# A transformer block on one core: Q, K and V from three fp32r terms in place of one fp32 product

## The chip, the core and the metric

The kernel runs on one core of one Trainium2 chip. The metric is the device time in microseconds (us) of one execution; three runs of the kernel before took 2234.7, 2240.11 and 2238.15 us, median 2238.15. A further execution was profiled; it took 2240.41 us, with a span of 2238.5 us between its first and last instruction.

## The reference

It is one conditioned transformer block on x of shape (4, 1024, 512), with 16 heads of 32 and an MLP of 2048:

```
mod = silu(c) @ ada_w.T + ada_b                     # six vectors per batch
h   = layernorm(x) * (1 + scale_msa) + shift_msa
q, k, v = split(h @ qkv_w.T + qkv_b)
a   = softmax(where(mask, q @ k.T * HD**-0.5, -1e9)) @ v
x   = x + gate_msa * (a @ proj_w.T + proj_b)
h   = layernorm(x) * (1 + scale_mlp) + shift_mlp
x   = x + gate_mlp * (gelu(h @ fc1_w.T + fc1_b) @ fc2_w.T + fc2_b)
```

All inputs are fp32.

## The kernel before

The work is cut into 16 steps, n = 4b + g: batch b (0 to 3) and group g (0 to 3) of four heads. A step has a **score stage** of 32 tiles (scores of 128 queries against 1024 keys; VectorE takes the row maximum, L1135, ScalarE the exponential and its sum, L852) and a **key stage** of 32 tiles (the same scores transposed, exponential on ScalarE, L866, and the product with V on TensorE, L1421). The four steps of batch 0 are "lone" (`m is None`). From step 4 on, each step also carries one quarter (index m) of the MLP of the batch before: fc1 with GELU between the projection and the scores, fc2 as fillers between the score tiles. The four quarters of the last batch's MLP run alone at the end.

*How products are made.* fc1 and fc2 use operands split into an fp32r rounding ("high", a cast) and the remainder ("low", a subtraction on GpSimd), and add three fp32r products: low weight with high input, high with high, high weight with low input (L1237, L1258). Q, K and V use plain fp32 matmuls on `h1` and `w_qkv` (L1264, L1271). A fp32 matmul leaves two records in the trace, an fp32r one a single record.

*Order around Q, K and V in a step with an MLP part.* At the end of the key stage TensorE computes half 0 of the next step's Q (L1512) and the last product with V; VectorE turns that into `attn_ch` (L1172). The next step begins with Q half 1 and both halves of K (L1330 to L1336); VectorE adds bias and mask (L1048), ScalarE casts (L808, L813), GpSimd makes the low parts (L618, L623), and SP copies them into the stacked operands `q_st` and `k_st` (L418, 24 DMAs). TensorE meanwhile transposes V (L1346), projects the previous group (L1301; VectorE adds the result, L1035), and does fc1 (L1241), eight tiles i. Each tile passes ScalarE's GELU (L747), VectorE's cast `u_high` (L1023) and GpSimd's `u_low` (L605), through a ring of four buffers; `u_high` of the first tile waits for the stacked operands. The first eight fillers of the score stage are the V pieces of the next step, the other 24 the fc2 terms.

*Special steps.* In steps 4, 8 and 12 (`ln2`) the last projection and the second layernorm of the finished batch stand between Q half 1 and K; its chain goes over VectorE (L1035, L953), ScalarE (L730, L701), GpSimd (L612). In steps 3, 7 and 11 (`ln1`) the input of the next batch is normalised, transposed and scaled into `h1` (L691, `norm_evacuate`): even tiles by ScalarE, odd ones by VectorE, in steps 7 and 11 between the fc1 tiles, in step 3 ahead of the scores. In steps 7, 11 and 15 (`fin`) GpSimd finishes a batch (L639).

*Weights.* SP loads fc1 and fc2 weights in turn into `w_raw`, each as soon as the previous split is done (L441, L445). The fc1 cast `fc1_high` (L1011) runs on VectorE in the middle of the key stage (L1158), its subtraction `split_low` (L592) right after; the fc2 cast (L765) is one ScalarE instruction of 2048 columns before score tile 2 (L846). The QKV weights of the next step are loaded behind the K stack (L524), and VectorE scales the Q part (L994).

VectorE, ScalarE, GpSimd, TensorE and SP each run their own program in the order written; semaphores tie them together.

## Time and profile before

| | |
|---|---|
| median of three runs | 2238.15 us |
| profiled execution, its own time | 2240.41 us |
| its span | 2238.5 us |
| instructions | 24630 |
| TensorE busy | 94% |
| VectorE / ScalarE / GpSimd busy | 53% / 63% / 26% |
| mean granted TensorE clock | 0.977 of full speed |

Busy time of an engine is the time in which it executes an instruction; TensorE's matmuls are pipelined, so a matmul's own duration is longer than its place in a row of matmuls, and the pace is read from the length of the whole row. The chain of waits follows the work that ended last back to the beginning. In a timeline, the bracket at the end of a line gives the idle time of the engine before it and what ended it; "x4" are four instructions run together, with their joint length.

### The profile page before, as it was taken

The numbers are of one execution on the slowest core, as the hardware profiler recorded it, in microseconds if no ns is written. First come the engines' busy times: TensorE is split into PE (matmuls) and PEld (weight loads), VectorE is DVE, ScalarE is ACT, GpSimd is POOL, SyncE is SP. The second block draws the span as 40 slices with busy tenths as digits, with TensorE's granted clock in tenths as the row PEclk, the third lists the DMA queues.
The fourth block names the chain that finished last, engine by engine and source line by source line (L and its number), as shares of the span: only waits on it lengthen the run. The fifth ranks groups of instructions, "written<-read, shape, count | busy, mean of one in ns | idle before, by whom it ended". The sixth has DMA issues, their size and how long they took to land.

```text
span 2238.5 us, 24630 instructions
## 1 busy us (share of the span) xinstructions
PE 2112.1 (94%) x8800; PEld 1255.8 (56%) x8800; DVE 1175.9 (53%) x1670; ACT 1415.2 (63%) x1994; POOL 576.6 (26%) x433
## 2 busy tenths in 40 slices
PE   7899988999999999999999999999999999997998
PEld 5444435365564746556374565736556474655777
DVE  4747638374372736658263464847527262564324
ACT  3688888588384766868557384868828476485111
POOL 1301100170212213433120311156121121344432
PEclk9989999999999999999999999999999999999999
DMA  4803110341303014161320303145030300412111
GB/s 159 245 16 77 40 39 1 117 124 58 71 26 89 24 40 118 39 189 48 94 58 21 73 22 92 67 116 158 21 71 25 89 23 25 132 39 80 38 57 37
DMA packets 56577, 160.02 MB, mean 71 GB/s; under 512 B 8451, under 2 KB 11027, under 8 KB 51619
## 3 DMA queue, kind: packets, MB, share of 16 engines
q1 hardware_dynamic: 56486, 158.82, 24.5%
q8 instruction: 56, 0.92, 0.2%
q14 instruction: 35, 0.29, 0.0%
HBM read 92.64 MB, written 14.70 MB: 48 GB/s over the span
## 4 chain that ended last, share of the span: by engine, by line
PE 75%; DVE 11%; ACT 9%; issue 4%; POOL 1%; DMA 0%; SPq 0%; ACTq 0%; DVEq 0%
PE tail L1278 12%; PE tail L1241 12%; PE tail L1421 11%; PE pair L1497 11%; PE pair L1271 7%; PE pair L1483 7%; DVE neg_max L1135 7%; PE pair L1241 4%; ACT probs L866 3%; PE pair L1301 3%; ACT pair L852 3%; PE tail L1264 2%; DVE attn_acc L1035 1%; POOL h_lo L612 1%; ACT x_next L730 1%
## 5 line engine op out<-in xcount | busy, mean ns | idle before, releaser
L1135 DVE TENSOR_REDUCE neg_max<-pair 128x1 f32<-128x1024 f32 x512 | 610.7, 1219 | 55.0 <-PE pair L1483 42.3
L852 ACT ACTIVATE pair<-pair,neg_max 128x1024 f32<-128x1024 f32 x512 | 557.3, 1089 | 120.4 <-DVE neg_max L1135 110.4
L866 ACT ACTIVATE probs<-pair 128x1024 f32<-128x1024 f32 x512 | 492.7, 1022 | 84.9 <-PE pair L1497 45.8
L1483 PE MATMUL pair<-k_st,q_st 97*128 97x512 f32 x896 | 334.8, 456 | 27.5 <-ACT pair L852 21.5
L1497 PE MATMUL pair<-q_st,k_st 99*128 99x512 f32 x896 | 287.6, 441 | 16.7 <-ACT probs L866 16.1
L1421 PE MATMUL tail<-probs,v_tok 128*32 128x512 f32 x2048 | 276.2, 618 | 2.3 <-ACT probs L866 2.3
L1497 PEld LDWEIGHTS pair<-q_st,k_st 99*128 99x128 f32 x896 | 154.1, 196 | 210.2 <-ACT probs L866 148.2
L597 POOL TENSOR_TENSOR w_lo<-w_raw,w_hi 128x512 fp32r<-128x512 f32 x112 | 140.0, 1282 | 467.1 <-DVE fc_bias L1017 413.6
L1483 PEld LDWEIGHTS pair<-k_st,q_st 97*128 97x128 f32 x896 | 165.8, 192 | 145.3 <-ACT pair L852 81.2
L605 POOL TENSOR_TENSOR u_lo<-u_full,u_hi 128x512 fp32r<-128x512 f32 x128 | 168.0, 1319 | 219.1 <-DVE u_hi L1023 219.1
L1023 DVE CAST u_hi<-u_full 128x512 fp32r<-128x512 f32 x128 | 77.4, 611 | 273.2 <-ACT u_full L747 227.8
L1172 DVE TENSOR_TENSOR attn_ch<-tail,den_bc 128x512 f32<-128x512 f32 x32 | 22.1, 692 | 341.6 <-PE tail L1421 340.6
L1271 PE MATMUL pair<-h,w_qkv 128*128 128x512 f32 x416 | 187.3, 603 | 2.4 <-DVE w_qkv L998 2.4
L747 ACT ACTIVATE u_full<-tail,fc_bias 128x512 f32<-128x512 f32 x96 | 66.1, 689 | 190.8 <-PE tail L1241 190.6
L1271 PEld LDWEIGHTS pair<-h,w_qkv 128*128 128x128 f32 x416 | 77.6, 191 | 111.2 <-issue 103.6
L1264 PE MATMUL tail<-h,w_qkv 128*128 128x512 f32 x256 | 129.7, 591 | 0.0
L618 POOL TENSOR_TENSOR q_lo<-qf,q_hi 128x1024 fp32r<-128x1024 f32 x16 | 37.6, 2353 | 328.8 <-ACT q_hi L808 328.6
L1241 PE MATMUL tail<-h_hi,w_lo 128*128 128x512 f32 x384 | 110.1, 408 | 6.9 <-ACT h_hi L738 6.9
L1040 DVE TENSOR_TENSOR mlp_acc<-tail,mlp_acc 128x512 f32<-128x512 f32 x128 | 87.6, 684 | 52.0 <-PE tail L1278 51.6
L1241 PE MATMUL tail<-h_lo,w_hi 128*128 128x512 f32 x384 | 105.8, 397 | 2.8 <-POOL h_lo L612 2.8
L1241 PE MATMUL tail<-h_hi,w_hi 128*128 128x512 f32 x384 | 105.9, 397 | 0.0
L1278 PE MATMUL tail<-w_hi,u_lo 128*128 128x512 f32 x384 | 105.6, 397 | 0.0
(136 smaller groups left out, 2675.5 us busy)
## 6 DMA issues: line engine op xcount, KB each, us to landing
w_raw<-in_wfc SPq DMA_DIRECT2D x16, 1026.0 KB, 5.1
w_raw<-in_wfc SPq DMA_DIRECT2D x16, 1024.0 KB, 4.9
q_st<-q_hi SPq DMA_DIRECT2D x112, 128.0 KB, 2.4
k_st<-k_hi SPq DMA_DIRECT2D x112, 128.0 KB, 2.4
w_qkv<-in_wqkv SPq DMA_DIRECT2D x17, 769.5 KB, 4.4
x_next<-in_x SPq DMA_DIRECT2D x4, 2048.0 KB, 8.6
attn_acc<-in_x SPq DMA_DIRECT2D x4, 2048.0 KB, 10.1
mlp_acc<-in_fc_b SPq DMA_DIRECT2D x4, 2048.0 KB, 16.5
```

The lines of the kernel that those rows point to most:

```text
L597: done = nc.gpsimd.tensor_tensor(lo[:, cols], w_raw[:, cols], hi[:, cols].bitcast(F32), ALU.subtract)
L605: nc.gpsimd.tensor_tensor(u_lo[:, j, cols], u_full[:, i % 4, :], u_hi[:, j, cols].bitcast(F32), ALU.subtract).then_inc(u_ready, 1)
L852: nc.scalar.activation(dst[:, :], dst[:, :], ACT.Exp, bias=neg_max[:, t:t + 1], accum_out=den[:, t:t + 1]).then_inc(exp_done, 1)
L866: nc.scalar.activation(probs[:, (kt % 2) * HG + h, :], place(units, "key", j)[:, :], ACT.Exp).then_inc(exp_done, 1)
L1135: nc.vector.tensor_reduce(neg_max[:, t:t + 1], place(units, "score", t)[:, :], AX_X, ALU.max, negate=True).then_inc(neg_max_ready, 1)
L1241: last = nc.tensor.matmul(dst, w[:, (k * JT + j) * P:(k * JT + j + 1) * P], h[:, k, half * N:(half + 1) * N], start=a == 0 and k == 0, sto ...
L1264: last = nc.tensor.matmul(tail_place(place), w_qkv[:, (2 * KT + k) * P:(2 * KT + k + 1) * P], h1[:, k, half * N:(half + 1) * N], start=k = ...
L1271: last = nc.tensor.matmul(dst, w_qkv[:, (i * KT + k) * P:(i * KT + k + 1) * P], h1[:, k, half * N:(half + 1) * N], start=k == 0, stop=k == ...
L1278: last = nc.tensor.matmul(tail[:, half * N:(half + 1) * N], u[:, j, tt * P:(tt + 1) * P], w[:, j * C:(j + 1) * C], start=term == 0 and j = ...
L1421: last = nc.tensor.matmul(tail[h * HD:(h + 1) * HD, half * N:(half + 1) * N], v_tok[:, kt, h * HD:(h + 1) * HD], probs[:, (kt % 2) * HG + ...
L1483: last = nc.tensor.matmul(dst[:, half * N:(half + 1) * N], stacks(n)[0][0:MAX_ROW, h, qt * P:(qt + 1) * P], stacks(n)[1][0:MAX_ROW, h, hal ...
L1497: last = nc.tensor.matmul(dst[:, half * N:(half + 1) * N], stacks(n)[1][0:MAX_ROW + 2, h, kt * P:(kt + 1) * P], stacks(n)[0][0:MAX_ROW + 2 ...
```

## The change

1. **Three terms.** Input and weights of Q, K and V are held as high and low parts (`h1_hi`, `h1_lo`, `qkv_hi`, `qkv_lo`), and each fp32 matmul of 128 x 128 x 512 becomes three fp32r matmuls (`three_terms`).
2. **Splitting the weights.** VectorE scales, copies the biases and casts (`qkv_high`, three casts of 512 columns), GpSimd subtracts (`qkv_low`, three instructions). With an MLP part this happens inside fc1, after its tile 2; in the lone steps in the key stage for the step after next, and for step 1 at the start of step 0, whose scores now wait for it.
3. **Splitting the input.** The scaled tile goes back into `x_next`. Even tiles are cast by ScalarE and subtracted by GpSimd; odd tiles are cast and subtracted by VectorE (`odd_high`).
4. **fc weights where they land.** `w_in` shares its memory with `w_lo`, so the low part is written over the raw weights. The fc2 weights come in four chunks, each loaded when fc1 has used that chunk for the last time; VectorE casts two of them after its GELU casts of tiles 5 and 6, ScalarE two before score tiles 0 and 2. The fc1 weights are loaded when fc2 is done.
5. **Shared memory.** `w_hi` shares memory with `den_bc` and `den_row`; so `fc1_high` moves behind the last `attn_ch` product of the step. `attn_ch` shares with half of the GELU ring and with `gate1` and `row2`, so `gate1` is loaded in every step (L451), not once per batch. The fc1 weights are laid out tile by tile, so that fc1 and the chunks free them in order.
6. **Order.** In a step's SP program the loads now come as: Q and K stacks, QKV weights, attn_acc, w_proj, fc2 chunks, gate1, the max rows and denominators, fc1 weights. The fc2 terms of the first two token tiles are paired, so that the terms with low weights come two slots later. At the start the QKV weights are loaded between the first two ada matrices.

The diff, cut to its core:

```
-FC2_HIGH_AT = 2
+FC2_CHUNK_AT = {0: 2, 2: 3}
+FC2_ON_DVE = 2
+QKV_SPLIT_AFTER = 2
...
-        slots = list(enumerate(values + [("fc2", tt, term) for tt in range(TT) for term in range(3)]))
+        paired = [("fc2", tt, term) for terms in ((0, 1), (2,)) for tt in range(2) for term in terms]
+        slots = list(enumerate(values + paired + [("fc2", tt, term) for tt in range(2, TT) for term in range(3)]))
...
+        (w_hi,), (den_bc, den_row) = in_turn(
+            [("w_hi", [P, FC1_W], F32R)],
+            [("den_bc", [P, S], F32), ("den_row", [2 * HG, S], F32R)],
+        )
...
+        (w_lo,), (w_in,), (gate_bias, gate_rows) = in_turn(
+            [("w_lo", [P, FC1_W], F32R)],
+            [("w_in", [P, FC1_W + JT], F32)],
...
+        (qkv_lo,), (qkv_in,) = in_turn([("qkv_lo", [P, QKV_W], F32R)], [("qkv_in", [P, QKV_W + 3], F32)])
...
+        (u_23,), (attn_ch,), (gate1, row2) = in_turn(
+            [("u_23", [P, 2, N], F32)],
+            [("attn_ch", [P, S], F32)],
+            [("gate1", [P, C], F32), ("row2", [P, C], F32)],
+        )
...
             def load_fc2(m, g):
...
-                sp.wait_ge(w_ready, 2 * m + 1)
-                sp.dma_start(w_raw[:, 0:FC2_W], at(wfc2, g)).then_inc(raw_loaded, 16)
...
+                for c in range(JT):
+                    sp.wait_ge(fc1_full, JT * HALVES * m + JT + c + 1)
+                    sp.dma_start(w_in[:, c * C:(c + 1) * C], at(wfc2, g)[:, c * C:(c + 1) * C]).then_inc(chunk_loaded[c], 16)
+
+            def load_fc1(m, g):
+
+                sp.wait_ge(fc2_full, TT * m)
+                sp.dma_start(w_in[:, :], at(wfc1, g)).then_inc(raw_loaded, 16)
...
+            def qkv_low(n):
+
+                pool.wait_ge(qkv_hi_ready, n + 1)
+                for c in range(3):
+                    cols = slice(c * N, (c + 1) * N)
+                    done = nc.gpsimd.tensor_tensor(qkv_lo[:, cols], qkv_in[:, cols], qkv_hi[:, cols].bitcast(F32), ALU.subtract)
+                done.then_inc(qkv_ready, 1)
...
+                    for i in range(JT * HALVES):
+                        u_low(m, (i,))
+                        if ln1 is not None and i >= 2 and i % 2 == 0:
+                            norm_low(0, ln1, (i - 2,))
+                        if more and i == QKV_SPLIT_AFTER + 1:
+                            qkv_low(n + 1)
...
-            def fc2_high(m, alone=False):
-
-                act.wait_ge(raw_loaded, 32 * m + 32)
-                nc.scalar.activation(fc_weights(1, alone)[0][:, :], w_raw[:, 0:FC2_W], ACT.Copy).then_inc(w_hi_ready, 1)
+            def fc2_high(m, c, alone=False):
+
+                hi, _, raw = fc_weights(1, alone)
+                cols = slice(c * N, (c + 1) * N)
+                act.wait_ge(chunk_loaded[c], 16 * (m + 1))
+                nc.scalar.activation(hi[:, cols], raw[:, cols], ACT.Copy).then_inc(w_hi_late, 1)
...
+            def odd_high(which, b, tiles):
+
+                for t in tiles:
+                    dve.wait_ge(norm_t[which], TT * b + t + 1)
+                    norm_evacuate(False, which, b, t)
+                    dve.wait_ge(odd_out[which], TT // 2 * b + t // 2 + 1)
+                    nc.vector.tensor_copy(highs[which][:, :, t * P:(t + 1) * P],
+                                          x_next[:, t, :].rearrange("p (k c) -> p k c", c=P)).then_inc(odd_split[which], 1)
+                    if which == 0:
+                        cols = slice(t * P, (t + 1) * P)
+                        dve.wait_ge(odd_split[0], TT // 2 * b + t // 2 + 1)
+                        nc.vector.tensor_tensor(h1_lo[:, :, cols], x_next[:, t, :].rearrange("p (k c) -> p k c", c=P),
+                                                h1_hi[:, :, cols].bitcast(F32), ALU.subtract).then_inc(odd_low_ready, 1)
...
+
+            def qkv_high(n):
 
                 dve.wait_ge(wqkv_loaded, 16 * n + 16)
-                for cols in (slice(0, KT * P), slice(QKV_W, QKV_W + 1)):
-                    nc.vector.tensor_scalar(w_qkv[:, cols], w_qkv[:, cols], SCALE, None, ALU.mult).then_inc(wq_scaled, 1)
+                nc.vector.tensor_scalar(qkv_in[:, 0:KT * P], qkv_in[:, 0:KT * P], SCALE, None, ALU.mult).then_inc(wq_scaled, 1)
+                nc.vector.tensor_scalar(qkv_bias[:, 0:1], qkv_in[:, QKV_W:QKV_W + 1], SCALE, None, ALU.mult)
+                nc.vector.tensor_copy(qkv_bias[:, 1:3], qkv_in[:, QKV_W + 1:QKV_W + 3])
+                for c in (1, 2, 0):
+                    if c == 0:
+                        dve.wait_ge(wq_scaled, n + 1)
+                    cols = slice(c * N, (c + 1) * N)
+                    done = nc.vector.tensor_copy(qkv_hi[:, cols], qkv_in[:, cols])
+                done.then_inc(qkv_hi_ready, 1)
...
+            def u_high(m, n, ln1=None, more=False, alone=False):
                 for i in range(JT * HALVES):
                     j, half = i % JT, i // JT
                     dve.wait_ge(gelu_ready, JT * HALVES * m + i + 1)
-                    nc.vector.tensor_copy(u_hi[:, j, half * N:(half + 1) * N], u_full[:, i % 4, :]).then_inc(u_hi_ready, 1)
+                    nc.vector.tensor_copy(u_hi[:, j, half * N:(half + 1) * N], u_full(i)).then_inc(u_hi_ready, 1)
                     if ln1 is not None and i >= 2 and i % 2 == 0:
-                        evacuate1(ln1, i - 1)
+                        odd_high(0, ln1, (i - 1,))
+                    if more and i == QKV_SPLIT_AFTER:
+                        qkv_high(n + 1)
+                    c = i - (1 if alone else JT + 1)
+                    if 0 <= c < FC2_ON_DVE:
+                        fc2_high(m, c, alone)
                 if ln1 is not None:
-                    evacuate1(ln1, TT - 1)
+                    odd_high(0, ln1, (TT - 1,))
...
-                if m is not None:
-                    fc1_high(m + 1)
-                elif n < G - 1:
-                    scale_q_weights(n + 2)
-                else:
-                    fc1_high(0)
+                if m is None and n < G - 1:
+                    qkv_high(n + 2)
                 if known(n, 0):
                     variance1(1)
                 if known(n, 1):
...
+                if m is not None or n == G - 1:
+                    dve.wait_ge(attn_ready, HALVES * (n + 1))
+                    fc1_high(m + 1 if m is not None else 0)
...
+            def three_terms(dst, i, half, k):
+
+                cols = slice((i * KT + k) * P, (i * KT + k + 1) * P)
+                w_low = qkv_lo[:, cols]
+                for a, (w, h) in enumerate(((w_low, h1_hi), (qkv_hi[:, cols], h1_hi), (qkv_hi[:, cols], h1_lo))):
+                    last = nc.tensor.matmul(dst, w, h[:, k, half * N:(half + 1) * N],
+                                            start=k == 0 and a == 0, stop=k == KT - 1 and a == 2)
+                return last
+
...
-                    pe.wait_ge(wqkv_loaded, 16 * (n + 1))
-                last = nc.tensor.matmul(tail_place(place), w_qkv[:, (2 * KT + k) * P:(2 * KT + k + 1) * P],
-                                        h1[:, k, half * N:(half + 1) * N], start=k == 0, stop=k == KT - 1)
+                    pe.wait_ge(qkv_ready, n + 1)
+                last = three_terms(tail_place(place), 2, half, k)
...
-                last = nc.tensor.matmul(dst, w_qkv[:, (i * KT + k) * P:(i * KT + k + 1) * P],
-                                        h1[:, k, half * N:(half + 1) * N], start=k == 0, stop=k == KT - 1)
+                last = three_terms(dst, i, half, k)
...
+                            if ln1 is not None and part == 0:
+                                pe.wait_ge(low_ready[0], TT // 2 * ln1 + TT // 4 * (i + 1))
+                                pe.wait_ge(odd_low_ready, TT // 2 * ln1 + TT // 4 * (i + 1))
...
-                        pe.wait_ge(wq_scaled, 2 * n + 4)
+                        pe.wait_ge(qkv_ready, n + 2)
```

## Rows read from the trace of the kernel before

**Rows 1.** page part 1, whole span: busy us (share) xinstructions
```profile
PE 2112.1 (94%) x8800; PEld 1255.8 (56%) x8800; DVE 1175.9 (53%) x1670; ACT 1415.2 (63%) x1994; POOL 576.6 (26%) x433
```

**Rows 2.** chain that ended last, its longest pieces: start us, us, engine tile line, records
```profile
36.18 15.62 PE pair L1271 x32
51.80 6.88 PE tail L1264 x16
561.90 3.63 PE pair L1271 x8
567.39 10.50 PE pair L1271 x24
586.55 22.41 PE tail L1241 x96
```

**Rows 3.** the same chain inside step 5's score stage
```profile
620.09 0.86 PE tail L1264 x2
```

**Rows 4.** window, score stage of step 1: us, busy of PE, PEld, DVE, ACT, POOL
```profile
158.00:200.00 42.00, 40.65 (x126) 22.05 (x125) 39.42 (x43) 34.85 (x58) 6.79 (x4) 1.00 0.35 76
```

**Rows 5.** timeline of DVE, key stage of step 5: start us, us, line
```profile
671.72 1.42 DVE L1016 CAST w_hi<-w_raw 128x512 fp32r<-128x512 f32 x4
673.06 0.16 DVE L1017 COPY fc_bias<-w_raw 128x4 f32<-128x4 f32 x1
```

**Rows 6.** timelines of DVE and POOL, fc1 of step 4
```profile
467.31 3.64 DVE L1023 CAST u_hi<-u_full 128x512 fp32r<-128x512 f32 x4 [8.11 <-DMA k_st<-k_lo]
467.82 8.40 POOL L605 TENSOR_TENSOR u_lo<-u_full,u_hi 128x512 fp32r<-128x512 f32 x6 [3.72 <-DVE u_hi L1023]
```

**Rows 7.** timeline of DVE, start of step 5
```profile
574.49 0.75 DVE L1048 SCALAR_TENSOR_TENSOR kf<-pair,w_qkv,mask_u 128x512 f32<-128x512 f32 x1 [2.68 <-PE pair L1271]
```

**Rows 8.** timeline of DVE, step 4
```profile
432.88 0.75 DVE L1048 SCALAR_TENSOR_TENSOR qf<-pair,w_qkv,mask_u 128x512 f32<-128x512 f32 x1 [2.25 <-PE pair L1271]
433.81 1.48 DVE L1035 TENSOR_TENSOR attn_acc<-pair,attn_acc 128x512 f32<-128x512 f32 x2 [0.18 <-PE pair L1301]
478.49 4.63 DVE L1135 TENSOR_REDUCE neg_max<-pair 128x1 f32<-128x1024 f32 x4
```

**Rows 9.** timeline of DVE and window of fc1, step 7
```profile
830.73 0.75 DVE L1048 SCALAR_TENSOR_TENSOR qf<-pair,w_qkv,mask_u 128x512 f32<-128x512 f32 x1 [2.25 <-PE pair L1271]
...
851.10:874.50 23.40, 21.71 (x110) 17.65 (x109) 8.84 (x25) 11.65 (x24) 10.34 (x8) 1.00 0.18 49
```

**Rows 10.** timeline of DVE, behind step 15
```profile
2025.79 1.48 DVE L1035 TENSOR_TENSOR attn_acc<-pair,attn_acc 128x512 f32<-128x512 f32 x2 [0.56 <-PE pair L1301]
```

**Rows 11.** groups by line: busy us, mean ns | idle before
```profile
L597 POOL TENSOR_TENSOR w_lo<-w_raw,w_hi 128x512 fp32r<-128x512 f32 x112 | 140.0, 1282 | 467.1 <-DVE fc_bias L1017 413.6 <-ACT w_hi L768 53.2
L1190 DVE TENSOR_TENSOR mlp_acc<-mlp_acc,row 128x512 f32<-128x512 f32 x8 | 5.5, 692 | 0.3
L738 ACT ACTIVATE h_hi<-x_next 128x512 fp32r<-128x512 f32 x16 | 10.1, 630 | 0.5
```

**Rows 12.** timeline of ACT, score stage of step 5
```profile
613.54 1.90 ACT L768 ACTIVATE w_hi<-w_raw 128x2048 fp32r<-128x2048 f32 x1
```

**Rows 13.** windows of 1 us in fc1 of step 4, last figures DMA share and GB/s
```profile
475.00:476.00 1.00, 1.00 (x6) 0.82 (x5) 0.65 (x1) 0.32 (x1) 1.00 (x1) 1.00 1.02 387
476.00:477.00 1.00, 1.00 (x6) 0.77 (x6) 0.50 (x1) 0.00 (x0) 0.64 (x2) 1.00 0.53 201
```

**Rows 14.** timeline of DVE, start of step 3
```profile
332.37 5.20 DVE L703 TENSOR_SCALAR h<-pair,mod 128x128 f32<-128x128 f32 x16 [2.50 <-PE pair L1228]
```

**Rows 15.** timeline of DVE and PE, start of step 0
```profile
68.14 0.47 DVE L998 TENSOR_SCALAR w_qkv<-w_qkv 128x512 f32<-128x512 f32 x2
68.86 0.70 PE L1483 MATMUL pair<-k_st,q_st 97*128 97x512 f32 x2 [1.37 <-DVE w_qkv L998]
```

**Rows 16.** windows, score to key stage of step 0
```profile
104.00:108.00 4.00, 0.00 (x0) 0.00 (x0) 3.97 (x4) 0.49 (x1) 2.09 (x2) 0.54 0.78 178
108.00:112.00 4.00, 2.58 (x5) 1.18 (x5) 2.58 (x3) 2.97 (x6) 0.00 (x0) 0.50 0.00 0
```

More of the change, by code:

```diff
@@ L313, in block_kernel @@
         raw_loaded = sem("raw_loaded")
+        chunk_loaded = [sem(f"fc2_chunk_loaded{c}") for c in range(JT)]
         w_hi_ready = sem("w_hi_ready")
+        w_hi_late = sem("w_hi_late")
         w_ready = sem("w_ready")
@@ L362, in fc_weights, with u_full @@
         def fc_weights(part, alone):
-            return (w2_hi, w2_lo) if part and alone else (w_hi, w_lo)
+            return (w2_hi, w2_lo, w2_in) if part and alone else (w_hi, w_lo, w_in)
+        def u_full(i):
+            return (u_01, u_23)[i % 4 // 2][:, i % 2, :]
+        highs, lows = (h1_hi, h2_hi), (h1_lo, h2_lo)
+        spare_row = k_st[:, 0, 0:C].bitcast(F32)
         def place(units, what, i):
@@ L651, in step @@
             def step(n, g, m, b, ln1=None, ln2=None, fin=None):
+                more = not (known(b, B - 1) and known(g, G - 1))
                 if m is not None or known(n, 0):
@@ L786, in _ @@
             set_mask_rows(0)
-            for t in range(0, TT, 2):
-                evacuate(0, 0, t)
+            even_high(0, 0, range(0, TT, 2))
             def lone_start(n, ln1):
```

345 lines of the change are left out of this document (189 added, 156 removed).

## The prediction

> **What bounds the kernel now.** I read the engine shares first [rows 1]: TensorE is busy 94% of the span, VectorE 53%, ScalarE 63%. That would make every saved TensorE microsecond a saved microsecond, so the next view is the chain of waits [rows 2]. In an inner step (5, 6, 9, 10, 13, 14) it runs through TensorE without a break from the end of the key stage through Q, K, the projection and fc1. The eight records of Q half 0 take 3.63 us, the 24 of Q half 1 and K take 10.50 us. An fp32 matmul leaves two records, so one costs 0.875 to 0.907 us. The 96 fp32r matmuls of fc1 take 22.41 us, 0.2334 us each; three terms in place of one fp32 matmul are 0.70 us. That is the prize: about 0.18 us for each of 384 matmuls, some 69 us if all of them stood on the path.
>
> They don't. In the score stage a V piece takes 0.86 us [rows 3], but there VectorE's maxima and ScalarE's exponentials keep nearly the same pace: in the score stage of step 1 VectorE is busy 39.42 of 42 us [rows 4]. So I go stage by stage and ask what ends last there.
>
> **The change part by part.** Step numbers are n of the code. The sum is made against the profiled execution (2240.4 us; span 2238.5); the median of the three runs shown is 2238.15, and I carry the difference over to it.
>
> *Q half 0*, end of steps 3 to 14: 12 terms at 0.2334 are 2.80 us in place of 3.63. ScalarE's last exponentials are done by then. 12 x 0.83 = 10.0 us less.
>
> *Q half 1 and K*: 36 terms, 8.40 us in place of 10.50 [rows 2]. At the seven boundaries before steps 5, 6, 9, 10, 13, 14 and 15 nothing else ends later: 7 x 2.1 = 14.7 us less. Before steps 4, 8, 12 the path is VectorE's second layernorm, before steps 7 and 11 it is VectorE's variances; there I count nothing.
>
> *fc1 weights split late.* Their high parts share memory with the softmax denominators, so VectorE's four casts move from the middle of the key stage, where they hid, to behind the last attention product, ahead of the Q masks. There they took 1.42 + 0.16 us [rows 5] with GpSimd idle. In their new place GpSimd subtracts chunk by chunk right behind them. Four casts beside a running GpSimd took 3.64 us, 0.91 each, while GpSimd's own went on [rows 6]. I take 3.64 + 0.16 = 3.8 us; ends 1.6 and 5.7. For inner steps this is hidden: VectorE waits 2.68 us before a K mask [rows 7]. In steps 4, 8, 12 it waits 2.25 us before the second Q mask and 0.5 in its additions [rows 8]: 3.8 - 2.75 = 1.0 us late. Steps 7 and 11 have the same 2.25 us [rows 9], and then variances without a gap: 1.55 us late. At the end of step 15 there is no Q; VectorE waits 0.56 us [rows 10]: 3.2 us late.
>
> The Trainium skill, SBUF — State Buffer, "Two separate sides", says that such a cast and a GpSimd instruction lock each other out for the whole instruction. By that rule a cast would cost 0.43 plus GpSimd's 1.28 [rows 11], 1.7 us; the row has 0.91 on average. What follows by the full lock is the second rival.
>
> *The V pieces and the fc2 weights.* Four tiles of V are 0.16 us shorter each (0.64), and ScalarE's 1.90 us cast of fc2 weights [rows 12] becomes two of 0.63 [rows 11], 0.64 less. From the first exponential to the first fc2 product that is 1.28 us. Against it, VectorE now has two fc2 casts and the QKV split between its GELU casts; GpSimd is then busy nearly throughout, so I let the last two casts be 0.48 us slower each and the first maximum 0.96 us late. Six inner steps: 6 x (0.96 - 1.28) = 1.9 us less. Were VectorE not late: 7.7 less.
>
> *fc2 chunks in steps 4, 8, 12.* They are loaded only when fc1 has used each chunk of w_in, on the queue behind the 2 MB of attn_acc. The transfers now run at 387 GB/s until about 476.6 us [rows 13]; 256 KB more is 0.7 us, with the 1.0 us shift 478.3. Then VectorE does four casts, 3.64 us: first maximum at 481.9 in place of 478.49 [rows 8], 3.4 late, less 1.28: 3 x 2.1 = 6.4 us more. Ends, against today: 1.3 less each if the chunks are in time, 7 more each if every cast waits for a whole GpSimd instruction.
>
> *The h1 split.* Every odd tile now gets a cast and a subtraction on VectorE behind its evacuation. A subtraction of this size is 0.69 us [rows 11], the cast 0.91 [rows 6]. In step 3 the whole of it stands before the first maximum: VectorE's 5.20 us [rows 14] grow by 4 x 1.6 = 6.4 us (4.5 to 10), and the stage behind is VectorE's, so 6.4 us more. In steps 7 and 11 it is spread over fc1: 4 x 1.6, the QKV split 3.3 (scaling 0.47, two small copies, three casts), two fc2 casts 1.8, eight GELU casts slower by 0.48: 15.3 us more work, against 23.4 - 8.84 = 14.6 us of idle [rows 9]. The last tile's 1.6 us can't hide, and the work clumps behind the last GELUs; I take 3.5 us (1 to 8). With the 1.55 us above, less 1.28: 2 x 3.8 = 7.5 us more. The even tiles' casts on ScalarE (0.63) fit between GELUs.
>
> *Start.* Q, K, V of step 0 take 15.62 + 6.88 us from 36.18 [rows 2]. Q half 1 now waits for VectorE's split, until 36.2 + 6.4 = 42.6; 60 terms later it is 56.6, 2.1 us earlier than today. But the first scores of step 0, today at 68.86 behind a 0.47 us scaling, then wait for the QKV weights of step 1: on VectorE the scaling and three casts at the 0.36 us pitch of [rows 5], 1.6 us, on GpSimd three subtractions of 1.28 [rows 11, 15]. 1.6 + 3.85 - 0.47 - 2.1 = 2.9; with the hand-over 3.0 us more. The score stages of steps 0 to 2 give 0.5 us each back, VectorE being nearly full [rows 4]: 1.5 less.
>
> *Step 15*: 3.2 late, less 0.64 for ScalarE's cast (no V there): 2.6 more.
>
> *Counted at nothing*: twelve more loads of gate1 and the late fc1 load (cover: the key stage, over 20 us; without it 5 us a step); the chunks issued by SP, which has nothing urgent queued behind them; GpSimd's QKV subtractions (cover: GELU's ring of four); in the last four MLPs, the fc1 split between the fc2 additions (cover: 22 us of fc2; without it 3.8 us each, three times).
>
> Sum: -10.0 - 14.7 - 1.9 + 6.4 + 6.4 + 7.5 + 3.0 - 1.5 + 2.6 = -2.2 us. **Forecast 2236 us**, no change that can be told.
>
> **Rivals.** *Costs hide* (faster). VectorE's casts run at the unhindered 0.36 to 0.43 us and chunks arrive in time. Then nothing is late before steps 4, 8, 12; V gives 1.28 in nine steps (11.5); steps 7 and 11 come out even; step 3 costs 4.5, the start 2.0, the lone steps give 3, step 15 costs 0.4. -24.7 - 11.5 + 4.5 + 2.0 - 3 + 0.4 = -32.3: 2206 us. For it: VectorE has over 40% idle; against: the 0.91 us casts were measured in just such a stretch.
>
> *VectorE and GpSimd block each other more* (slower). It decides from the point where a cast beside GpSimd costs 1.1 us rather than 0.91. At 1.7: steps 4, 8, 12 cost 5.1 more each, V 1.6 more in six steps, steps 7 and 11 some 10 more each, step 3 3.2, step 15 1.9: +50 us, 2286; half way, the likelier, 2261 us. For it: 15.3 us of work against 14.6 of idle, with no slack.
>
> *The clock* (slower). At the start of step 0's key stage TensorE stood idle for 4 us and then ran at a granted clock of 0.50, which is 1.2 GHz [rows 16]. Steps 3, 7 and 11 get new idle stretches of 4 to 6 us before the scores; at half the clock a score tile may take up to twice its 1.3 us (42 us for 32 tiles [rows 4]); two or three such tiles at three places: 10 us, 2246 us. TensorE: Matmul & The Clock Gate, "Why this matters for your kernels" in the Trainium skill, speaks against idle gaps between bursts for this reason; the row agrees.
>
> **How the numbers follow.** A measurement of this kernel tells 0.2% (4.5 us) from no change. Chances: my sum 0.45 (its own range 2226 to 2246), costs hide 0.27, blocking 0.20, clock 0.08. The sum's case is two fifths faster by over 0.2%, two fifths within, one fifth slower. Faster: 0.18 + 0.27 = 0.45; same 0.19; slower 0.08 + 0.20 + 0.08 = 0.36. The range, 2206 to 2266, reaches from the first rival's time to a little beyond the middle of the second.
>
> **What would show it.** Right: Q and K at 0.70 us per former matmul, inner steps 3 to 4 us shorter, steps 3, 7, 11 and 4, 8, 12 longer, the casts behind the last attention product near 0.9 us. Wrong: those casts at 0.4 us, or over 1.3; the first maximum of steps 7 and 11 not late, or over 8 us late; TensorE waiting in fc1; low clock after the new waits.

## The result and the profile after

The changed kernel takes 2265.81 us (median of four runs, 2259.11 to 2267.31) against 2239.04 for the kernel before (2234.7 to 2240.11): the ratio is 1.0125 [1.0107, 1.0143], **1.25% slower**. The profiled execution has a span of 2262.8 us. The forecast was 2236 us, no change.

Of the page of the changed kernel, the busy time of each engine, which answers to [rows 1], and the shares of the chain of waits, which the page of the kernel before has as in the second fence:

```profile
PE 2084.2 (92%) x9184; PEld 1347.1 (60%) x9184; DVE 1322.6 (58%) x1795; ACT 1411.3 (62%) x2024; POOL 678.7 (30%) x497
PE 65%; DVE 17%; ACT 9%; issue 5%; DMA 2%; POOL 1%; SPq 1%; DVEq 0%; ACTq 0%
```

```profile
PE 75%; DVE 11%; ACT 9%; issue 4%; POOL 1%; DMA 0%; SPq 0%; ACTq 0%; DVEq 0%
```

TensorE is busy 28 us less, not the 69 that the products alone would save (its other work takes longer where the clock is low, as shown below), and the span is 24 us longer. VectorE is busy 147 us more; its share of the chain has grown from 11% to 17%, and TensorE's has fallen from 75% to 65%.

The chain of waits in step 5, an inner step (start, duration, engine, tile, line, records), beside [rows 2]:

```profile
582.77 8.45 PE pair L1382 x36
594.00 5.87 PE pair L1425 x12
599.88 21.80 PE tail L1357 x96
```

The products do what they should: 36 terms of Q half 1 and K in 8.45 us, 0.235 us each, where the kernel before took 10.50. So where did it go? The length of each step, from the end of its predecessor's last product with V to the end of its own, worked out from the two traces:

| steps | before, us | after, us | change | my sum |
|---|---|---|---|---|
| 0 | 157.8 | 163.9 | +6.1 | +2.5 |
| 1, 2 | 171.2 | 170.9 | -0.3 | -1.0 |
| 3 | 100.2 | 104.0 | +3.8 | +5.6 |
| 4, 8, 12 | 413.5 | 429.6 | +16.2 | +3.9 |
| 7, 11 | 273.0 | 290.5 | +17.5 | +5.8 |
| 5, 6, 9, 10, 13, 14 | 778.9 | 758.4 | -20.5 | -19.5 |
| 15 and what is behind it | 343.9 | 345.4 | +1.5 | +0.5 |

Two groups of steps hold nearly all of the miss: 4, 8, 12 and 7, 11, 24 us together.

**Steps 7 and 11.** Timelines of VectorE, TensorE and GpSimd at the start of step 7 (start, duration, line, tile; in brackets the idle time before it and what ended it), beside [rows 9]:

```profile
836.25 3.64 DVE L1109 CAST w_hi<-w_in 128x512 fp32r<-128x512 f32 x4
839.81 1.26 DVE L1112 COPY fc_bias<-w_in 128x4 f32<-128x4 f32 x1
847.77 1.40 DVE L1155 SCALAR_TENSOR_TENSOR kf<-pair,qkv_bias,mask_u 128x512 f32<-128x512 f32 x2
853.07 0.69 DVE L1142 TENSOR_TENSOR attn_acc<-pair,attn_acc 128x512 f32<-128x512 f32 x1 [1.57 <-PE pair L1425]
...
850.96 7.32 PE L1425 MATMUL pair<-w_proj,attn_ch 128*128 128x512 f32 x12 [4.56 <-DVE attn_acc L1142]
...
836.76 5.69 POOL L648 TENSOR_TENSOR w_lo<-w_in,w_hi 128x512 fp32r<-128x512 f32 x4 [79.31 <-DVE w_hi L1109]
```

VectorE's four casts of the fc1 weights take 3.64 us, as I had it, but the copy of four columns behind them takes 1.26 us, not 0.16. The first K mask comes 12.4 us after the step's start (9.8 before), the projection's additions are late with it, TensorE waits 4.56 us for one of them, and fc1 begins at 22.4 us (18.5). That copy, over all its 16 executions (min/median/max in ns):

```profile
L1112 DVE COPY fc_bias<-w_in x16: 1227/1257/1262, 443.2 to 2205.1; 128x4 f32<-128x4 f32 x16
```

Further on in the same step, VectorE and GpSimd at the end of fc1:

```profile
877.77 1.67 DVE L1073 TENSOR_TENSOR h_lo<-x_next,h_hi 128x512 fp32r<-128x512 f32 x1
879.36 1.52 DVE L1125 CAST u_hi<-u 128x512 fp32r<-128x512 f32 x1
880.80 1.51 DVE L1119 CAST w_hi<-w_in 128x512 fp32r<-128x512 f32 x1
882.24 1.53 DVE L1125 CAST u_hi<-u 128x512 fp32r<-128x512 f32 x1
883.69 1.36 DVE L782 TENSOR_SCALAR x_next<-pair,mod 128x128 f32<-128x128 f32 x4
...
890.91 1.65 DVE L1073 TENSOR_TENSOR h_lo<-x_next,h_hi 128x512 fp32r<-128x512 f32 x1
892.48 8.42 DVE L1247 TENSOR_REDUCE neg_max<-pair 128x1 f32<-128x1024 f32 x7
...
878.85 1.75 POOL L660 TENSOR_TENSOR u_lo<-u,u_hi 128x512 fp32r<-128x512 f32 x1
880.55 1.48 POOL L667 TENSOR_TENSOR h_lo<-x_next,h_hi 128x512 fp32r<-128x512 f32 x1
882.00 1.49 POOL L660 TENSOR_TENSOR u_lo<-u,u_hi 128x512 fp32r<-128x512 f32 x1
```

The casts of `u_hi` and `w_hi` last 1.44 us from start to start, and GpSimd's subtractions beside them 1.45 to 1.70: the two engines go in step, one instruction each. The subtraction on VectorE takes 1.67 us (0.69 for the addition of this size in [rows 11]). The scaling out of PSUM (L782, four in 1.36 us) is not longer than in the kernel before. The first maximum stands at 892.48, 57.1 us after the step's start; it was 47.4 before. From VectorE's first GELU cast to there, beside the window of [rows 9] (columns: window, its length, busy us of PE, PEld, DVE, ACT and POOL with their counts, granted clock, DMA share, GB/s; so in all windows below):

```profile
863.20:892.48 29.28, 23.71 (x114) 19.39 (x113) 25.01 (x40) 14.74 (x29) 22.31 (x17) 0.93 0.22 73
```

VectorE is busy for 25.01 us of it, where it was 8.84 before: 16.2 us more. The stretch is 5.9 us longer and begins 3.8 us later in the step, which together are the 9.7 us.

**Steps 4, 8, 12.** Timelines of SP, VectorE and TensorE in step 4, beside [rows 8, 13]:

```profile
476.93 0.44 SPq L564 DMA_DIRECT2D attn_acc<-in_x  x1
480.13 8.49 SPq L472 DMA_DIRECT2D w_in<-in_wfc  x4
...
489.24 1.00 DVE L1119 CAST w_hi<-w_in 128x512 fp32r<-128x512 f32 x1 [2.90 <-DMA w_in<-in_wfc]
491.62 1.53 DVE L1119 CAST w_hi<-w_in 128x512 fp32r<-128x512 f32 x1
494.49 3.47 DVE L1247 TENSOR_REDUCE neg_max<-pair 128x1 f32<-128x1024 f32 x3
...
496.99 1.22 PE L1614 MATMUL pair<-k_st,q_st 97*128 97x512 f32 x2 [3.62 <-ACT pair L936]
```

SP issues attn_acc at 476.93 and the first fc2 chunk at 480.13, behind it; the chunk lands at 489.2, VectorE waits 2.90 us for it, then its two fc2 casts take 1.00 and 1.53 us with a GELU cast behind each, and the first maximum comes at 494.49, 6.3 us later in the step than in the kernel before. TensorE waits 3.62 us for ScalarE and comes back at half clock:

```profile
494.50:503.00 8.50, 6.01 (x15) 4.77 (x16) 6.39 (x7) 6.83 (x12) 8.36 (x7) 0.60 0.19 62
```

(The clock is 0.60 on average over these 8.5 us; in the trace the score pairs take 1.05 us in it and 0.63 behind it.)

**The clock** is lower on the whole, and not only there:

```profile
core 0: 2262.8 us, clock 0.956
```

0.956 in place of 0.977 is, in 2262.8 us, about 199 us at 1.2 GHz where the kernel before had 103. Part of it stands where nothing else had gone wrong. The same 10 us at the start of the key stage, in steps 5, 6, 9 and 10:

```profile
667.70:677.70 10.00, 7.72 (x35) 2.97 (x34) 2.23 (x8) 8.56 (x10) 0.00 (x0) 1.00 0.27 82
793.10:803.10 10.00, 8.53 (x25) 3.83 (x24) 2.20 (x8) 8.72 (x10) 0.00 (x0) 0.66 0.18 48
1209.90:1219.90 10.00, 7.67 (x35) 3.05 (x34) 2.29 (x9) 8.57 (x10) 0.00 (x0) 1.00 0.26 79
1335.40:1345.40 10.00, 8.53 (x26) 3.64 (x25) 2.19 (x8) 8.72 (x10) 0.00 (x0) 0.67 0.19 57
```

Steps 5 and 9 run at full clock; steps 6 and 10, in which TensorE's waits are the same until the clock falls (0.67, 0.5 and 0.18 us), at 0.66 and 0.67. In the kernel before all inner steps are 129.8 us long and at full clock; now they are 125.6 to 126.1 or, with the low stretch, 127.0.

### The profile page after: what moved, and what is told of

The parts are those of the page before. It is cut to its first block, busy times and chain, and to the rows that moved or that the text cites. A ratio compares the mean times of both kernels' runs of the same rounds, so it can differ in the third digit from the quotient of the medians.

```text
span 2262.8 us, 25892 instructions
## 1 busy us (share of the span) xinstructions
PE 2084.2 (92%) x9184; PEld 1347.1 (60%) x9184; DVE 1322.6 (58%) x1795; ACT 1411.3 (62%) x2024; POOL 678.7 (30%) x497
## 4 chain that ended last, share of the span: by engine, by line
PE 65%; DVE 17%; ACT 9%; issue 5%; DMA 2%; POOL 1%; SPq 1%; DVEq 0%; ACTq 0%
PE tail L1402 12%; PE tail L1549 11%; PE pair L1628 11%; PE tail L1357 10%; DVE neg_max L1247 7%; PE pair L1614 7%; PE pair L1382 4%; PE pair L1357 4%; ACT pair L936 3%; ACT probs L950 3%; PE pair L1425 2%; DVE attn_acc L1142 2%; DVE w_hi L1109 1%; PE tail L1382 1%; DMA w_in<-in_wfc 1%
## 5 line engine op out<-in xcount | busy, mean ns | idle before, releaser
L1247 DVE TENSOR_REDUCE neg_max<-pair 128x1 f32<-128x1024 f32 x512 | 606.8, 1218 | 47.4 <-PE pair L1614 44.4
L648 POOL TENSOR_TENSOR w_lo<-w_in,w_hi 128x512 fp32r<-128x512 f32 x128 | 171.3, 1361 | 826.1 <-DVE w_hi L1109 812.6
L660 POOL TENSOR_TENSOR u_lo<-u,u_hi 128x512 fp32r<-128x512 f32 x128 | 178.1, 1410 | 196.6 <-DVE u_hi L1125 196.6
L1125 DVE CAST u_hi<-u 128x512 fp32r<-128x512 f32 x128 | 97.5, 780 | 182.2 <-ACT u L828 103.8
L828 ACT ACTIVATE u<-tail,fc_bias 128x512 f32<-128x512 f32 x96 | 66.3, 690 | 180.8 <-PE tail L1357 178.5
L1402 PE MATMUL tail<-w_hi,u_hi 128*128 128x512 f32 x512 | 139.4, 394 | 7.6 <-DVE u_hi L1125 5.8
L1402 PE MATMUL tail<-w_hi,u_lo 128*128 128x512 f32 x512 | 139.6, 394 | 0.0
L1402 PE MATMUL tail<-w_lo,u_hi 128*128 128x512 f32 x512 | 138.7, 393 | 0.0
L1402 PEld LDWEIGHTS tail<-w_hi,u_hi 128*128 128x128 f32 x512 | 96.1, 189 | 32.5 <-issue 7.4
L1402 PEld LDWEIGHTS tail<-w_hi,u_lo 128*128 128x128 f32 x512 | 97.0, 190 | 22.6
L1402 PEld LDWEIGHTS tail<-w_lo,u_hi 128*128 128x128 f32 x512 | 96.5, 188 | 22.5
## 6 DMA issues: line engine op xcount, KB each, us to landing
attn_acc<-in_x SPq DMA_DIRECT2D x4, 2048.0 KB, 10.4
```

Source lines behind the costliest of these rows:

```text
L648: nc.gpsimd.tensor_tensor(lo[:, cols], raw[:, cols], hi[:, cols].bitcast(F32), ALU.subtract).then_inc(w_ready, 1)
L660: nc.gpsimd.tensor_tensor(u_lo[:, j, cols], u_full(i), u_hi[:, j, cols].bitcast(F32), ALU.subtract).then_inc(u_ready, 1)
L1125: nc.vector.tensor_copy(u_hi[:, j, half * N:(half + 1) * N], u_full(i)).then_inc(u_hi_ready, 1)
L1247: nc.vector.tensor_reduce(neg_max[:, t:t + 1], place(units, "score", t)[:, :], AX_X, ALU.max, negate=True).then_inc(neg_max_ready, 1)
L1402: last = nc.tensor.matmul(tail[:, half * N:(half + 1) * N], u[:, j, tt * P:(tt + 1) * P], w[:, j * C:(j + 1) * C], start=term == 0 and j = ...
```

## The experiments

Three theories. *Theory 1*: VectorE's queue, and in it the waiting for GpSimd. *Theory 2*: TensorE's clock. *Theory 3*: the late landing of the fc2 chunks. Each kernel below is the changed kernel with one edit; differences are between medians, against 2265.81, and the ratio is to the kernel before, run beside it. That kernel itself took 2232.0 to 2254.5 us in these runs, at granted clocks of 0.982 to 0.966. Taken by the ratios in place of the medians, the gains below come out 1 to 8 us larger; so a few us of any difference are not told.

**fc1 casts on ScalarE.** The edit, at the end of a step:

```diff
-                    dve.wait_ge(attn_ready, HALVES * (n + 1))
-                    fc1_high(m + 1 if m is not None else 0)
...
+                    act.wait_ge(attn_ready, HALVES * (n + 1))
+                    fc1_high(m + 1 if m is not None else 0)
...
+                nc.scalar.activation(fc1_bias[:, :], w_in[:, FC1_W:FC1_W + JT], ACT.Copy)
+                for c in range(FC1_W // N):
+                    cols = slice(c * N, (c + 1) * N)
+                    nc.scalar.activation(w_hi[:, cols], w_in[:, cols], ACT.Copy).then_inc(w_hi_ready, 1)
```

> The four high casts of the fc1 weights and the copy of the fc1 bias go from VectorE to ScalarE, at the same place behind the last attention product; nothing else changes. Theory 1 (VectorE's queue: these casts, 3.6 us, and the 1.2 us bias copy behind them stand ahead of the masks and the variances): the first K mask of steps 7 and 11 comes 2.5 to 5 us earlier and with it fc1 and the scores, 4 to 5 us each; the additions behind step 15 come 3.5 us earlier; the layernorm of steps 4, 8 and 12 comes 1.5 to 2 us earlier; inner steps stay as they are. Together 15 to 20 us less than the changed kernel: 2246 to 2251 us. Theory 2 (TensorE's clock after the new idle stretches carries the loss): under 5 us, since the first maxima of steps 4, 8, 12 still come late. Theory 3 (the landing of the fc2 chunks): nothing in steps 7 and 11.

Measured: 2243.17 us, ratio 1.0014 [0.9995, 1.0033], 22.6 us less. Timelines of ScalarE and VectorE at the same place of step 7:

```profile
829.83 0.20 ACT L859 ACTIVATE fc_bias<-w_in 128x4 f32<-128x4 f32 x1 [5.19 <-DVE attn_ch L1294]
829.94 2.18 ACT L862 ACTIVATE w_hi<-w_in 128x512 fp32r<-128x512 f32 x4
...
831.95 0.75 DVE L1166 SCALAR_TENSOR_TENSOR qf<-pair,qkv_bias,mask_u 128x512 f32<-128x512 f32 x1 [1.57 <-PE pair L1390]
838.09 1.40 DVE L1166 SCALAR_TENSOR_TENSOR kf<-pair,qkv_bias,mask_u 128x512 f32<-128x512 f32 x2
```

ScalarE takes 0.20 us for the bias and 2.18 for four casts with GpSimd running beside it. The K masks come at 9.1 us after the step's start (12.4 in the changed kernel), fc1 at 17.6 (22.4), and the part behind step 15 takes 215.7 us (219.1). Theory 1 holds, a little beyond its range.

**GpSimd behind the casts.** To tell the work from the waiting, VectorE keeps the casts and GpSimd is held back:

```diff
 def split_low(part, m, alone=False):
+    if part == 0 and not alone:
+        pool.wait_ge(w_hi_ready, (JT + FC2_ON_DVE) * m + JT)
     for c in range(JT):
```

> One wait is added to the changed kernel: in the steps, GpSimd begins to subtract the fc1 weights only when VectorE's four casts and the bias copy are all done; VectorE does the same work at the same place. If the 4.9 us there are the work itself, nothing is won: 2262 to 2268 us. If two thirds of them are VectorE waiting for GpSimd's instructions, the casts and the copy take 1.6 us (as they did in the kernel before, in the middle of the key stage), the first K mask of steps 7 and 11 comes 3 us earlier, the additions behind step 15 too, the layernorm of steps 4, 8, 12 1.5 to 2 us: 15 to 22 us less, close to the run with the casts on ScalarE, 2243 to 2251.

Measured: 2247.66 us, ratio 1.0023 [1.0006, 1.004], 18.1 us less, by a wait that is only added. Timelines of VectorE and GpSimd at the start of step 7, and the copy over all its executions:

```profile
832.82 1.44 DVE L1111 CAST w_hi<-w_in 128x512 fp32r<-128x512 f32 x4
834.16 0.16 DVE L1114 COPY fc_bias<-w_in 128x4 f32<-128x4 f32 x1
...
841.85 1.40 DVE L1157 SCALAR_TENSOR_TENSOR kf<-pair,qkv_bias,mask_u 128x512 f32<-128x512 f32 x2
...
834.49 5.08 POOL L648 TENSOR_TENSOR w_lo<-w_in,w_hi 128x512 fp32r<-128x512 f32 x4 [80.05 <-DVE fc_bias L1114]
```

```profile
L1114 DVE COPY fc_bias<-w_in x16: 160/164/1262, 441.6 to 2183.1; 128x4 f32<-128x4 f32 x16
```

The four casts take 1.44 us, not 3.64, the copy 0.16, not 1.26; the K masks come at 9.9. Nothing was taken from VectorE's work, so two thirds of those 4.9 us were waiting for GpSimd.

**fc2 chunks ahead of attn_acc.**

```diff
+                load_wproj(n, g)
+                load_fc2(m, g)
                 if ln2 is not None:
                     sp.wait_ge(x1_stored, 16 * b)
                     sp.dma_start(attn_acc[:, :, :], row_block(x, b)).then_inc(acc_loaded, 16)
-                load_wproj(n, g)
-                load_fc2(m, g)
```

> In steps 4, 8 and 12 SP issues w_proj and the four fc2 chunks ahead of the 2 MB of attn_acc rather than behind them. Theory 3: the first chunk lands 3 us behind the fc1 tile that frees it (6.6 us in the changed kernel), VectorE's idle 2.9 us before its first fc2 cast go, and the first maximum of these three steps comes 2.5 to 3 us earlier: 7 to 9 us less, about 2258. Theory 1: VectorE is then held by its own casts, 0 to 1.5 us a step, 2262 to 2266. Steps 7 and 11 unchanged by all.

Measured: 2249.63 us, ratio 1.0049 [1.0029, 1.0069], 16.2 us less. DMA issues of the same stretch of step 4 (KB each, median us from issue to landing), in the changed kernel and here, and VectorE's first fc2 cast and first maximum here:

```profile
w_in<-in_wfc SPq DMA_DIRECT2D x4, 256.0 KB, 6.0
```

```profile
w_in<-in_wfc SPq DMA_DIRECT2D x4, 256.0 KB, 3.0
```

```profile
486.41 1.51 DVE L1119 CAST w_hi<-w_in 128x512 fp32r<-128x512 f32 x1
492.13 5.73 DVE L1247 TENSOR_REDUCE neg_max<-pair 128x1 f32<-128x1024 f32 x5
```

The median time to landing is 3.0 us, not 6.0. The wait in front of the cast is gone, the first maximum comes at 53.0 us after the step's start (55.6), and TensorE's 8.5 us behind its third V piece are at full clock. Steps 4, 8 and 12 are 139.7, 139.7 and 139.8 us long, 10.4 less together in the profiles: a little over theory 3. The other 6 us of the difference of medians I can't place; step 0 and the inner steps scatter by a few us with their low stretches.

**Odd h1 tiles off VectorE.**

```diff
                     norm_evacuate(False, which, b, t)
+                    if which == 0 and not known(b, 0):
+                        continue
...
+                    if ln1 is not None and i % 2 == 0 and i >= 4:
+                        odd_cast(ln1, i - 3)
...
+                        if ln1 is not None and i >= 5 and i % 2:
+                            norm_low(0, ln1, (i - 4,))
```

> For the odd h1 tiles of steps 3, 7 and 11 VectorE keeps only the evacuation; the cast goes to ScalarE, the subtraction to GpSimd (the start stays as it is). Work alone (theory 1 without blocking): 4 x (0.43 + 0.69) = 4.5 us of VectorE's queue go in each of the three steps, and the first maximum comes at most 4.5 us earlier: 10 to 13 us less, 2253 to 2256. Work and blocking (theory 1 as seen in the trace, 1.5 and 1.65 us for such a cast and subtraction beside GpSimd): in steps 7 and 11 the first maximum comes 6 to 8 us earlier, in step 3 4 to 5: 16 to 20 us less, 2246 to 2250. Rival: GpSimd, with 16 subtractions of 1.3 us and three of the QKV weights in one fc1, becomes the bound; then TensorE waits in fc1 or before the first V piece, and steps 7 and 11 gain under 3 us.

Measured: 2256.22 us, ratio 1.0064 [1.0038, 1.009], 9.6 us less (13.7 by the ratios): about the size of the work alone. The end of fc1 on VectorE in step 7:

```profile
881.36 1.52 DVE L1143 CAST u_hi<-u 128x512 fp32r<-128x512 f32 x1 [1.17 <-ACT u L837]
884.08 1.47 DVE L1137 CAST w_hi<-w_in 128x512 fp32r<-128x512 f32 x1
889.63 1.23 DVE L1265 TENSOR_REDUCE neg_max<-pair 128x1 f32<-128x1024 f32 x1 [1.40 <-PE pair L1632]
```

Less came back than the trace's 1.5 and 1.65 us promised. The lines show two limits that stayed: the other casts still go in step with GpSimd, which now has four more subtractions, and in front of the first maximum VectorE now waits 1.40 us for TensorE's first score pair, which in the trace starts 0.1 us behind VectorE's last scaling out of PSUM. The first maximum of steps 7 and 11 is 3.0 and 4.2 us earlier, that of step 3 2.7.

**QKV casts on ScalarE.**

```diff
-                        qkv_high(n + 1)
+                        qkv_high(n + 1, casts=False)
...
+                    if more and i == QKV_SPLIT_AFTER + 1:
+                        qkv_casts(n + 1)
```

> The three casts of the QKV weights in steps 4 to 14 go from VectorE to ScalarE, behind its fourth GELU; the scaling stays on VectorE. Theory 1: in steps 7 and 11, where VectorE's work is packed up to the first maximum, 1.1 to 3 us less each; in steps 4, 8, 12 nothing, because VectorE waits 2.9 us for the first fc2 chunk behind them anyway; 2 to 6 us less in all, about 2261 us. Theory 2 and theory 3: no change. If ScalarE's GELUs came late by the casts instead, TensorE would wait in fc1 and the time would rise by up to 2 us a step.

Measured: 2259.46 us, ratio 1.008 [1.0058, 1.0102], 6.4 us less, but at another place than I had expected. Steps 7 and 11 stay as they were (144.5 and 145.3 us). In steps 4, 8 and 12 ScalarE waits for the QKV weights to land, its GELUs come late and fc1 ends 4.6 us later; yet the first maximum comes at 55.1 us (55.6), and steps 4 and 8 are 3.6 and 4.3 us shorter, step 12 2.1 longer. TensorE now waits 2.64 us in fc1 of step 4 and no longer behind the third V piece. The step lengths go with the low clock: 6.8 us in steps 4 and 8 where the changed kernel had 17.1, and 17.1 in step 12 where it had 6.8.

**Products that nobody reads, at the scores.** They write to PSUM that is free at that point and change no result:

```diff
+                if m is not None and ln1 is not None:
+                    for _ in range(20):
+                        nc.tensor.matmul(pair[2][:, 0:N], qkv_hi[:, 0:P], h2_hi[:, 0, 0:N], start=True, stop=True)
...
+                            if m is not None and t == 2 and (ln1 is not None or ln2 is not None):
+                                for _ in range(14):
+                                    nc.tensor.matmul(tail_place(1), qkv_hi[:, 0:P], h2_hi[:, 0, 0:N], start=True, stop=True)
```

> Products that nobody reads keep TensorE busy in the new idle stretches: 20 of 0.23 us before the scores of steps 7 and 11, and 14 behind the third V piece in steps 4, 7, 8, 11, 12. The results stay as they are. Theory 2: the granted clock stays at full speed at the start of these score stages; the tiles that took 2.1 us at half clock take 1.2 to 1.3, and most of the loss comes back: 12 to 20 us less, 2246 to 2254. Theory 1: the first maxima come as late as before; only the 1 to 3 us per step that the half clock costs behind them come back: 5 to 10 us less, 2256 to 2261.

Measured: 2257.79 us, ratio 1.0081 [1.0062, 1.01], 8.0 us less, as theory 1 has it. Where the products stand the clock stays up (the same stretch of step 4 as above):

```profile
494.90:503.40 8.50, 7.58 (x31) 5.23 (x30) 8.13 (x8) 7.25 (x13) 8.33 (x7) 1.00 0.20 62
```

but the first maxima of steps 7 and 11 come at 57.0 us, as late as ever. The 8.0 us are a net gain: steps 5, 9 and 13 now have a low stretch in the key stage, and the six inner steps are together 6.0 us longer in this profile (764.4 against 758.4).

**Products that nobody reads, at the key stage.**

```diff
                         last.then_inc(score_t_full, 1)
+                        if m is not None and i < 6:
+                            if i == 0:
+                                pe.wait_ge(fc2_added, TT * m + TT - 1)
+                            for _ in range(2):
+                                nc.tensor.matmul(tail_place(0), h1_hi[:, 0, 0:P], h2_hi[:, 0, 0:N], start=True, stop=True)
```

> Two products that nobody reads behind each of the first six key tiles of every step with an MLP part, where TensorE has 2 us of short waits. If those waits are what lets the clock fall at the start of the key stage in about half of the inner steps (steps 6, 10, 14 at 127.0 us against 125.7 for steps 5, 9, 13), all of them come to 125.2 to 125.7, and steps 7 and 11 lose their low clock in the key stage: 6 to 10 us less, 2256 to 2260. If the clock falls for another reason, the products only cost: 0 to 0.5 us more a step, 2266 to 2272.

Measured: 2246.73 us, ratio 1.0018 [0.9998, 1.0039], 19.1 us less, twice what I had expected. The 10 us at the start of the key stage, steps 5 and 6:

```profile
663.40:673.40 10.00, 9.41 (x48) 5.53 (x46) 2.51 (x9) 8.92 (x12) 0.00 (x0) 1.00 0.13 27
789.10:799.10 10.00, 9.41 (x47) 5.33 (x45) 2.25 (x9) 8.72 (x10) 0.00 (x0) 1.00 0.16 39
```

All six inner steps are now 125.4 to 125.6 us. Is that the change's doing? The same products in the **kernel before**:

> The kernel before with the products that nobody reads at the start of the key stage. Its inner steps are at full clock without them (129.8 us each), only steps 4, 7, 8, 11 and 15 have low clock there. If the half clock at the key stage is worth as much there as in the changed kernel, 1.3 to 1.7 us come back in each of the five: 5 to 9 us less, about 2231. Where the clock does not fall, the products cost nothing or up to 0.5 us a step: 2238 to 2244 if that outweighs it.

Measured: 2230.8 us, ratio 0.993 [0.9907, 0.9953], 9.3 us less than its 2240.06. So about half of the 19 us is a loss that the kernel before had as well, and the other 10 came with the change (by the ratios 16 of 24, and 8). With intervals of 4 to 5 us on either side of such a gain, that the change has a part in it rests more on the traces: the low stretches of steps 6, 10 and 14, which the kernel before does not have.

**Together.** The three edits that move or reorder work (fc1 casts on ScalarE, chunks first, odd tiles off VectorE):

> Three edits together: fc1 casts on ScalarE, fc2 chunks ahead of attn_acc, odd h1 tiles off VectorE. If VectorE's queue is the cause at all three places, the gains add up but for what they share (the first maximum of steps 4, 8, 12): 42 to 50 us less than the changed kernel, 2216 to 2224, clearly below the kernel before. If ScalarE or GpSimd take over as the bound, 2230 or more.

Measured: 2225.26 us, ratio 0.9918 [0.9888, 0.9949], 40.5 us less, just short of the range. With the products at the key stage:

> The same three edits and the products that nobody reads at the start of the key stage. If these keep the clock up, 5 to 10 us below the kernel with the three edits alone; if not, 0 to 5 us above it.

Measured: 2209.97 us, ratio 0.9853 [0.9815, 0.9891], 15.3 us below the three edits alone, where I had expected 5 to 10. Span and granted clock of this kernel, the fastest:

```profile
core 0: 2208.9 us, clock 0.975
```

More such products, before the scores of steps 0, 3, 7, 11 and behind the third V piece:

> The three edits and the products at the start of the key stage, and more products that nobody reads: 22 before the scores of step 0 (TensorE waits there for the split of the QKV weights), 16 before those of step 3, 14 before those of steps 7 and 11, 8 behind the third V piece of steps 4, 7, 8, 11, 12. If the half clock behind these idle stretches costs what the rows show (4 tiles at 2.1 us in place of 1.2 to 1.3 in each), 5 to 12 us less than without them: 2198 to 2205. If the first maxima bound these stretches anyway, 2206 to 2212.

Measured: 2211.99 us, ratio 0.985 [0.9828, 0.9873]: nothing more is won, and it is the second of the two cases expected. The clock is at 0.981 then, but step 3 is 1.2 us longer than without them and step 4 1.8, since the products outlast the waits they were to fill.

Last, no work moved at all: the one wait on GpSimd, the chunks first, and the products at the key stage:

> The changed kernel with no work moved between engines: the one wait that keeps GpSimd out of VectorE's casts at the end of the step, the fc2 chunks ahead of attn_acc, and the products that nobody reads at the start of the key stage. If waiting for GpSimd, the landing of the chunks and the clock are the loss, the three gains measured singly (18, 16 and 19 us) add up for the most part, but for what the first two share in steps 4, 8, 12: 42 to 50 us less than the changed kernel, 2216 to 2224; steps 4, 8, 12 near 137 us, 7 and 11 near 139, inner steps 125.3. The odd h1 tiles stay on VectorE, so it stays 6 to 12 us above the kernel with the three edits and these products (2210). If VectorE's work itself is the loss, over 2235.

Measured: 2220.82 us, ratio 0.991 [0.9882, 0.9938], 45.0 us less than the changed kernel, in the expected range. Steps 4, 8 and 12 are 136.0, 137.6 and 136.0 us, steps 7 and 11 138.2 and 139.7, inner steps 125.3. What the change itself is then worth shows against the kernel before with the same products, 2230.8 us: this kernel is 10.0 us below it, but 0.2% by the ratios, within their intervals; the fastest kernel above is 20.8 us below it, 0.8%, clear of them.

## Why the prediction was wrong

**Right.** The gain: inner steps lose 3.4 us on average (3.25 in my sum), through Q, K and V, with the split hidden. That the two figures lie so close is in part luck: the inner steps at full clock lose 3.7 to 4.2 us, those with a low stretch 2.8. Step 3's cost (3.8 against 5.6) and that behind step 15 were right in kind. So was the place of each loss: the K masks of steps 7 and 11, the chunks in steps 4, 8, 12, the clump of work before the first maximum.

**Wrong: the price of a cast beside GpSimd.** The prediction put it thus: "Four casts beside a running GpSimd took 3.64 us, 0.91 each". That row [rows 6] is four casts drawn together. One by one, for this line and stretch (five casts, with the next one):

```profile
L1023 DVE CAST u_hi<-u_full x5: 423/1155/1521, 467.3 to 471.2; 128x512 fp32r<-128x512 f32 x5
```

The shortest is 0.42 us, the longest 1.52. The first two started before GpSimd did, the next two went at GpSimd's pace; 0.91 is the mean of the two kinds and the price of neither. By the rule of the Trainium skill that I set aside there, SBUF — State Buffer, "SBUF: two separate sides", such a cast waits out the whole GpSimd instruction; 1.5 us beside subtractions of 1.48 agrees, and so does a copy of four columns that takes 1.26. In my sum the copy had 0.16 us and VectorE's subtraction 0.69 in all places; the 4.9 us behind the last attention product lie inside its ends, 1.6 and 5.7, but I had taken 3.8. Behind the last attention product it is the copy that was mis-sized: the four casts took the 3.64 us forecast, two of them at 0.42 and two at 1.52 in step 7. So my sign of being right, those casts near 0.9 us, came true on average and told nothing, while two signs of being wrong came too: the first maximum of steps 7 and 11 over 8 us late, and low clock behind the new waits. The second rival named this mechanism, with 1.1 us for a cast as the point from which it decides, 1.7 as the full price and 2261 us "half way, the likelier"; I gave it 0.20. It is the largest single part of what happened, at 1.5 us for a cast. That its 2261 lies so near to 2265.8 is in part luck, since the chunks' late landing and the clock, which it does not have, took their share. That the range, to 2266, just holds the time is owed to this rival and not to my sum, which missed by 30 us.

What it cost. I had charged the casts behind the last attention product with 3 x 1.0 + 2 x 1.55 + 3.2 = 9.3 us; taking them off VectorE gave 22.6 back, and ending the waiting alone 18.1. In fc1 of steps 7 and 11 I had 15.3 us more work against 14.6 of idle. The amount was nearly right, 16.2 us in step 7, made up of other sizes: the three QKV casts ran while GpSimd was idle, at 0.41 us each, while many of the other casts and three of the four subtractions went at 1.5 and 1.65. What was wrong is where it falls: VectorE is idle for 4.3 us of the stretch, and the rest of the work stands behind the last GELUs. The first maximum came 9.7 us late, 3.8 of it from a late start of the stretch and 5.9 from its length, where I had 1.55 and 3.5.

**Wrong: the chunks.** "256 KB more is 0.7 us" took the transfers to end at 478.3 us, 49.1 into the step. The first chunk landed 50.4 us into the step, behind 2 MB, and VectorE, whose queue is in order, held the GELU casts behind it. The first maximum came 55.6 us into the step, where my sum had 52.7 (481.9 us in the trace before): 1.3 us of that are the landing, and 1.6 are again the casts, four in 5.25 us from 489.24 to 494.49 in place of 3.64. Issuing the chunks first won 2.6 us at the first maximum and some 10 us in three steps.

**Half right: the clock.** The third rival had 10 us, before the scores of steps 3, 7 and 11. The products at the scores gave 8.0 us back, those at the key stage 19.1 in this kernel and 9.3 in the one before. So the clock took some 8 to 10 us more at the key stages, inner steps among them, where the prediction had counted nothing at all. It is not the first cause: the wait on GpSimd, which touches no TensorE instruction, gave 18.1 us at a granted clock of 0.959 in its profile, against 0.956. Why steps 6 and 10 fall to 1.2 GHz and steps 5 and 9 do not stays open.

A slip in the chances: by the fifths named, the 0.45 of my sum gives 0.18, 0.18 and 0.09, not 0.18, 0.19 and 0.08; nothing hangs on it.

The single gains overlap (18.1 + 16.2 + 19.1 = 53.4, together 45.0), so they can't be added up to the 27 us by which the kernel was slower. Not settled: step 0, which took 157.9 to 163.9 us in the profiles of the changed kernel and its variants; its scores start 2.6 to 5.9 us later than before, of which the prediction had 3.0. Its length goes with its low clock on the whole (157.9 to 162.1 us where that is 27.3 us, 161.7 to 163.9 where it is 37.5), the start of its scores does not: the latest, 5.9 us, stands beside 27.3 and the earliest beside 37.5.
